# Attention over a dense graph: the loops of the score matmuls exchanged

**Profile.** The page is one execution under the profiler, slowest core; times in us unless marked ns, Lnnn a source line. Parts: engine busy times, 40 slices in busy tenths (PEclk is TensorE's granted clock), DMA queues, the critical chain, the costliest instruction groups (busy, mean ns, idle before and its releaser), DMA issues.

```text
span 1022.9 us, 15153 instructions
## 1 busy us (share of the span) xinstructions
PE 1008.8 (99%) x5902; PEld 901.1 (88%) x5902; DVE 551.5 (54%) x881; ACT 386.9 (38%) x455; POOL 162.5 (16%) x207
## 2 busy tenths in 40 slices
PE   7999999999999999999999999999999999999997
PEld 6999999988888888888888888888888898889886
DVE  5300001699875557555665566556655665566556
ACT  4333334433353335333533343334333443344332
POOL 0000000422221121112111211121112111211110
PEclk9999999999999999999999999999999999999999
DMA  8534476780130013001300120012001200100001
GB/s 295 222 154 208 181 308 248 294 268 6 55 119 0 0 55 119 0 0 54 114 5 0 54 103 15 0 54 91 27 0 54 82 37 0 54 0 0 0 0 54
DMA packets 16881, 85.21 MB, mean 83 GB/s; under 512 B 1286, under 2 KB 6042, under 8 KB 14052
## 3 DMA queue, kind: packets, MB, share of 16 engines
q1 hardware_dynamic: 16868, 85.05, 22.3%
HBM read 50.38 MB, written 34.66 MB: 83 GB/s over the span
## 4 chain that ended last, share of the span: by engine, by line
PE 97%; DVE 1%; DMA 1%; issue 0%; ACT 0%; SPq 0%; POOL 0%; POOLq 0%
PE ps L649 32%; PE ps L667 21%; PE ps L635 18%; PE ps L669 11%; PE ps L657 10%; PE ps L692 6%; DMA land<-in_wk 1%; DVE acc L550 0%; DVE acc L533 0%; ACT pt_hi L403 0%; DVE wk_lo L466 0%; ACT wk_hi L359 0%; DVE stats L539 0%; SPq L225 0%; POOL acc L290 0%
## 5 line engine op out<-in xcount | busy, mean ns | idle before, releaser
L667 PE MATMUL ps<-v,pt_hi 128*128 128x512 f32 (+1 forms) x968 | 346.6, 399 | 0.0
L403 ACT ACTIVATE pt_hi<-ps 128x1408 fp32r<-128x1408 f32 x88 | 118.5, 1347 | 406.7 <-PE ps L657 406.7
L669 PE MATMUL ps<-v,pt_lo 128*128 128x256 f32 (+1 forms) x968 | 270.6, 280 | 0.0
L509 DVE CUSTOM_DVE_ANT_0 prob<-ps,edge,floor 128x1354 f32<-128x1354 f32 x88 | 143.0, 1625 | 159.6 <-issue 159.6
L667 PEld LDWEIGHTS ps<-v,pt_hi 128*128 128x128 f32 (+1 forms) x968 | 177.5, 183 | 41.0
L649 PE MATMUL ps<-k_lo,q_hi 128*128 128x512 f32 x528 | 194.6, 369 | 0.0
L649 PE MATMUL ps<-k_hi,q_hi 128*128 128x512 f32 x528 | 194.3, 368 | 0.0
L649 PE MATMUL ps<-k_hi,q_lo 128*128 128x512 f32 x528 | 193.9, 367 | 0.0
L516 DVE TENSOR_TENSOR pt_lo<-ps,pt_hi 128x1408 fp32r<-128x1408 f32 x88 | 142.9, 1624 | 74.6 <-ACT pt_hi L403 74.6
L669 PEld LDWEIGHTS ps<-v,pt_lo 128*128 128x128 f32 (+1 forms) x968 | 179.0, 185 | 0.0
L317 POOL TENSOR_TENSOR q_hi<-qraw,zeros 128x256 fp32r<-128x256 f32 x88 | 70.7, 804 | 632.8 <-PE ps L649 632.8
(11 more groups left out here) (73 smaller groups left out, 1004.9 us busy)
## 6 DMA issues: line engine op xcount, KB each, us to landing
kraw<-k_spill SPq DMA_DIRECT2D x8, 1354.0 KB, 6.1
qraw<-q_spill SPq DMA_DIRECT2D x8, 1354.0 KB, 6.0
vraw<-v_spill SPq DMA_DIRECT2D x8, 1354.0 KB, 6.0
k_spill<-out_buf SPq DMA_DIRECT2D x4, 1804.0 KB, 5.7
v_spill<-out_buf SPq DMA_DIRECT2D x4, 1804.0 KB, 5.7
q_spill<-out_buf SPq DMA_DIRECT2D x4, 1804.0 KB, 5.7
edge<-in_adj SPq DMA_DIRECT2D x10, 677.0 KB, 10.6
k_spill<-out_buf SPq DMA_DIRECT2D x2, 1808.0 KB, 9.2
```

The lines of the kernel that those rows point to most:

```text
L403: nc.scalar.activation(pt2[b][0][:, :], ptp, ACT.Copy).then_inc(pt_hi, 1)
L509: nc.vector.tensor_tensor_reduce(out=prob[b][:, 0:N], in0=score, in1=edge[t][:, :], scale=2.0, scalar=floor[:, t:t + 1], op0=ALU.add, op1= ...
L667: nc.tensor.matmul(pv[b][0:rows, :], hi, v2[:, k, :, :].rearrange("p i n -> p (i n)"), start=k == 0, stop=False)
L669: last = nc.tensor.matmul(pv[b][0:rows, 0:D], lo, v2[:, k, 0, :], start=False, stop=k == TILES - 1)
```

**Starting point.**

| what | value |
|---|---|
| time, median of 3 runs (lowest to highest) | 1025.05 us (1024.67 to 1026.03) |
| span of the profiled execution | 1022.9 us |
| TensorE matmuls busy | 1008.8 us, 99% |
| TensorE weight loads busy | 901.1 us, 88% |
| VectorE busy | 551.5 us, 54% |
| ScalarE busy | 386.9 us, 38% |
| GpSimd busy | 162.5 us, 16% |
| mean granted clock of TensorE | 0.998 |

**Computes.**

```python
def attention(x, adj, Wq, Wk, Wv, Wout):          # x (1354, 256), adj (1354, 1354)
    q = (x @ Wq).reshape(h, n, d)                  # k and v likewise
    a = jnp.einsum('hnd,hmd->hnm', q, k) * d ** (-0.5)
    a = a + adj + adj
    mask = adj == 0.0
    a = jnp.where(mask, -1000000.0, a)
    a = jax.nn.softmax(a, axis=-1)
    a = jnp.where(mask, 0.0, a)
    out = jnp.einsum('hnm,hmd->hnd', a, v)
    return out.transpose(1, 0, 2).reshape(n, h * d) @ Wout

return _layernorm(x + attention(x, adj, Wq, Wk, Wv, Wout))
```

**Patch.** The two loops inside `scores` change places. The outer one now goes over the six products and the inner one over the three banks. The instructions are the same ones in another order.

```diff
                     pe.wait_ge(q_ready, h * TILES + t + 1)
                     pe.wait_ge(biased, after(h * TILES + t))
-                    for n0 in range(0, N, BANK):
-                        n1 = min(n0 + BANK, N)
-                        for n, (dc, (i, j)) in enumerate((dc, ij) for dc in range(DC) for ij in TERMS):
+                    for n, (dc, (i, j)) in enumerate((dc, ij) for dc in range(DC) for ij in TERMS):
+                        for n0 in range(0, N, BANK):
+                            n1 = min(n0 + BANK, N)
                             last = nc.tensor.matmul(score[:, n0:n1], q2[b][i][:, dc, :], k2[j][:, dc, n0:n1],
                                                     start=n == 0, stop=n == 5)
                     last.then_inc(scored, 1)
```

**Forecast.** The prediction took TensorE, busy 99% of the span, to bound the kernel. With columns streamed setting the time and bank changes and repeated weights giving nothing, its terms summed to zero: 1025.0 us, range 1021 to 1030.

**After the run.** About level: a run takes 0.36% more time than it did.

The changed kernel takes 1029.09 us (median of 6 runs, 1027.78 to 1029.86) against 1025.13 us (6 runs, 1024.67 to 1026.03). The ratio is 1.0036, with a 95% interval from 1.0024 to 1.0047: slower by 4 us, a small difference but clear of the noise.

The account below looks back on a forecast made before the run.

Parts of the forecast that it names:

- TensorE bounds the kernel and the steps reach the end undiluted: Whole kernel: TensorE busy 99% of the span; score matmuls, 326 us over 88 tiles, pass any step change to the end.
- no instruction, byte or wait changes: Score matmuls of L649: the same 18 matmuls a tile run between the same two waits; nothing removed or added.
- repeated weights save no load: Score matmuls: all weight loads expected again, 188 ns each, as well hidden behind matmuls, though weights repeat three or six times.
- a bank change is free: Score matmuls: leaving the bank 17 times a tile instead of twice costs nothing; crossing steps 0.24 us, staying 0.23 us.
- strongest way to the other side: Score matmuls: each bank change costs 0.01 us, 15 more in each of 88 tiles, 13 us, 1038 us; slower had chance 0.18.
- the columns streamed account for the time, whatever the bank: Score tile: twelve steps of 0.23 and six of 0.15 give 3.66 us, near the chain's 3.71, so order is neutral.
- the sum of zero: Whole kernel: the change's effects add up to nothing, time stays 1025 us; within 0.2% had chance 0.68.

**Why the prediction was wrong.**

**The main cause.** The new order streams the same columns, but reads the widths and the slices of k in another succession, and with it the steps of TensorE from one score matmul to the next are longer: 3737 ns in place of 3693 ns for the 18 matmuls of a tile, by the medians, 3.64 us over 88 tiles, of the 4 us measured. A kernel that took over all of the new order but the change of banks ran at 1028.43 us with the steps of the changed kernel by position; one that took over the changes of bank alone ran at 1024.88 us with, in seven of eight heads, the steps of the kernel before. That this is the succession of operands is shown. The mixed widths alone left the score steps at 325.93 us and the order of the slices alone at 326.31 us, so the full rise took both, with the reservation that these two kernels read some slices of k at other columns.

Why a given succession takes 229 ns for 512 columns at one place and 239 at another was not found. It depends on where the operands lie in memory, since padding k by 24 bytes a row, which also moved q by 64 bytes, turned the difference of the score steps round (328.6 us old, 326.2 us new); the medians of the whole padded kernels did not turn round, with 1029.44 us old and 1032.15 us new. It also depends on what ran before: with the banks alone changed, the same matmuls on the same operands took 3711 ns a tile in the last six tiles of the first head and 3693 in the loop of the other seven. What the other engines do at the time is not a likely cause: in the kernel before, VectorE was busy for 58.4 of 65 us in the first head and for 37.0 of 65 in the fifth, and the tiles of the loop took 3692 or 3693 ns in both.

**That TensorE bounds the kernel and the steps reach the end undiluted** was right: 4.65 us more of TensorE steps in the two profiles, 4.5 us more of span, and no new wait.

**That no instruction, byte or wait changes, and that repeated weights save no load** was right. The count of loads is the same, and with the order of the weights changed alone the kernel took 1025.22 us and the score steps 326.04 us, as before.

**That a bank change is free** was right. It was taken from one step of 0.24 us beside one of 0.23; to the nanosecond these were 238 and 226 ns, two of the uneven steps that a tile has within a bank as well, and with the banks alone changed the same two steps of the same tile came again. The forecast's strongest way to the other side, 0.01 us for each of 15 more bank changes and 1038 us, was therefore the wrong mechanism for the right side.

**The step that failed** is "the columns streamed account for the time, whatever the bank", from which the sum of zero followed. The sum priced a step by its width alone and put the differences between steps of one width at nothing. Twelve steps of 0.23 and six of 0.15 gave 3.66 us against 3.71 in the chain, and the gap of 0.05 us was passed over as rounding. But steps of one width are not equal: had each been as short as the shortest of its width, 229 and 149 ns, a tile would take 3642 ns. It took 3693 before and 3737 after, and it is this remainder, 51 ns a tile, that the order raised to 95: by 32 ns in the twelve steps of 512 columns and by 12 ns in the six of 330. Rows rounded to 10 ns cannot tell steps of 229 from 233, yet 1584 steps of which each is 2.5 ns longer are the whole 4 us. The start times of a few whole tiles would have shown that the steps of one width differ by 8 ns (229 to 237) in a pattern that repeats. That the forecast's range, up to 1030 us, still held the 1029.09 us is due to its width; no term of the sum pointed there.

**A second part lies outside the lines changed.** The 528 matmuls of L692 took 61.70 us in place of 60.27. Before, the 48 of a head began at 118 ns and fell to 113 ns within five or six steps; after, they stayed at 117 to 118 ns to the end. In the same kernel after, the 18 behind the second tile's scores fell to 113 again. These matmuls were not touched, so which pace a stretch of equal matmuls takes depends on what ran before it. The matmuls with v gave 0.85 us back in the same way, with steps of 232, 118, 231 and 112 ns where there had been 230 and 117. The 0.43 us of the projection stage come from its start, not from the change. Its first eight matmuls stepped 375 ns or more before and its first eleven after, where later ones step about 206 ns; behind the first 40 of its 864 matmuls the stage took 169.37 us in both. With everything but the banks changed none of them was slow, and the trace records the full granted clock from 11.7 us after the start, in place of 15.9 before and 16.7 after. This start alone let the stage vary between 177.8 and 180.1 us in kernels that leave it alone.

The Trainium skill, "TensorE: Matmul & The Clock Gate", section "Back-to-back issue gap", puts the warm gap of a single matmul at N / 2.4 + 2.5 ns, which would be 216 ns for 512 columns in either order, and the spacing in a stream of weight loads and matmuls of 512 columns at about 131 ns; it names no dependence on the succession. By the first of the two the 18 matmuls of a tile would take 3430 ns, an estimate from that page. The traces show 225 to 242 ns for 512 columns before and 226 to 240 after (the first step of a tile set aside), and 3693 and 3737 ns a tile, at a granted clock of 0.998, so the measurement decides. The same page, section "A second HAM failure mode: psum-queue depth-cycling", reports, for a bf16 kernel whose loop cycles through the banks, micro-idles and a clock that swings. The runs here show no such thing for this kernel: with 17 bank changes a tile the clock stayed at 0.998 and the time at 1024.88 us.

**What to carry to other kernels.**

When TensorE is busy to the end, steps of one width are not equal, from 229 to 239 ns for 512 columns here, and reordering a stream can move them by a few ns a step. Multiply such an amount by the number of matmuls before calling a reordering neutral: at 1584 matmuls 2.5 ns are 0.4% of this kernel. Changing the bank after every matmul, or keeping the weights through three or six, was free here. Compare orders by measuring the whole kernel, and again after anything moves in memory: with k padded, the order with the longer score steps became the one with the shorter, while the 528 matmuls of L692, which nobody had touched, took 3 us more.

**What the runs showed of the hardware.**

- A stream repeats its steps to a nanosecond or two, and the succession of the moving operand with its widths sets them, not the banks or the weights. The kernels with the old succession had the same 18 steps in the loop (3693 ns) with other banks or other weights, and the one with the new succession and the old banks had those of the changed kernel (3739 ns a tile of the loop).
- One stream can have more than one rhythm. The same 18 matmuls on the same operands took 3693 ns a tile in seven heads and 3711 ns in six tiles of the first head, in one and the same kernel. With the padding the new order went through three sums in turn, 3693, 3689 and 3702 ns.
- The steps depend on where the operands lie. With rows of k padded from 1354 to 1360 elements, which also moved q by 64 bytes, the same 18 matmuls in the old order took 3730 ns in place of 3693, and in the new order 3695 in place of 3737 (sums of the medians by position).
- Equal matmuls run at different paces. 48 matmuls of 256 columns in a row settled at 113 ns a step before and stayed at 118 ns after, where a later 18 of them fell to 113; with the padding they ran at 120 ns. The cause of these paces stays open.
